# Preparing the projection weights at the start, reloading them at the handover, and gating the x1 loads by tile

## The chip, the cores and the metric

The kernel runs on all 8 cores of one Trainium2 chip. Each core takes two of the 16 sequences; no core talks to another. The metric is the device time in microseconds of the slowest core. Engine names: PE is TensorE, ACT ScalarE, DVE VectorE, POOL GpSimd, SP the sync engine. SP, ACT and POOL each issue DMAs in a queue of their own.

## The reference

One transformer layer in float32 over x of 16 x 2048 x 1024, cut to its core:

```
h   = layernorm(x)
q, k, v = split(h @ Wqkv + bqkv)
a   = (q @ k^T) / sqrt(1024) * mask          # decay inside 128-blocks, 1 between blocks
x1  = x + (softmax(a) @ v) @ Wproj + bproj
h2  = layernorm(x1)
y   = x1 + (silu(h2 @ wg^T) * (h2 @ wu^T)) @ wd^T    # wg, wu, wd: int32 * (1/127), hidden 3072
```

Wproj is 1024 x 1024, float32 (4 MB).

## The kernel before

Every engine's program is a list, written by `Plan.op` in the order of the Python text and played in that order by `Plan.play`. An operation waits for the tokens it is given, each a semaphore and a count. A DMA that increments a semaphore also waits for that semaphore's count so far (the `extra` of `Plan.op`), so DMAs that share a semaphore run one after the other, whatever queue they are in.

Values that enter matmuls are split in two bf16 halves, hi (a cast, on ACT) and lo (value less hi, on DVE).

Before the stages, POOL converts the feed-forward weights from int32 to bf16, DRAM to DRAM, in 48 DMAs of the one semaphore `g_cv` (L284, L286) into `wg_scr` and `wu_scr`. Beside that, SP loads Wqkv in 8 pieces of 128 rows into `wtmp` and `wtmp2`, and ACT and DVE split each into `wq_hi` and `wq_lo` (L296 to L303).

Stage A takes 8 blocks (`st`) of 512 tokens: load x (L328), statistics on ACT and DVE (L339, L346 and after), normalise on DVE into `xnA` (L373), transpose on PE (L384), split (L394, L398), then q, k (L434, L439) and v (L469, L473), each as sums of three matmul groups (L218). q, k and v go to DRAM scratch from ACT's queue (L481, L499). The buffers `wtmp` and `wtmp2` lie over `qf_*` and `kf_*`.

The handover: after stage A's last stores have landed (`endA`), SP loads Wproj in 8 pieces into `wptmp` and `wptmp2`, ACT casts each to `wp_hi` (L516) and DVE forms `wp_lo` (L519), each load waiting until its buffer is free. Behind these loads on SP stand `k_hi`, `k_lo` (L543, 4 MB each, one after the other), the first q tile (L566) and x tile (L577). POOL loads `v_hi` and `v_lo` (L554, 4 MB each). The first scores (L597) wait for q, k and all of wp.

Stage B runs over 32 query tiles of 128: scores, softmax, transpose (L647), attention times v (L683), projection with `wp_hi`, `wp_lo` (L740), residual, and the store of `x1t` to `x1_scr` from POOL (L764).

Stage C takes 8 blocks (`u`) of 512 tokens. For each of 24 hidden chunks SP loads 128 columns of wg and wu (L888, L893) into two alternating buffers; PE forms gate and up (L218), ACT and DVE form and split h. Then 4 down-projections (`j`) follow (L964); DVE adds the residual out of `x1A` into `outA` (L972), and ACT's queue stores y. `x1A` has two halves of 4 tiles, for odd and even blocks. At the start of block u, `emit_x1_loads(u + 1)` (L822) puts the 4 loads of the next block in SP's queue, ahead of the weight loads of block u. They all wait for one list, `x1_readers` of that half: the normalisations (`t_xn2`, L831) and the outputs (`t_oev`, L972) of block u - 1. The half is the one that block u - 1 used, so the list ends with the last output of block u - 1. For u = 0 the half is unused and the loads have no gate.

Of the kernel before, what the change touches and what calls it, by code (L numbers as in the profile page):

```python
# [8 lines left out]
BF16 = mybir.dt.bfloat16  # L9
# [3 lines left out]
OP = mybir.AluOpType  # L13
# [47 lines left out]
def build_program(B=2, S=2048, D=1024, H=3072):  # L61
    nc = bass.Bass("TRN2", target_bir_lowering=False)
    DC = D // 128
# [4 lines left out]
    NSUB = TA // 128  # L68
# [12 lines left out]
    wproj_h = nc.dram_tensor("wproj", [D, D], F32, kind="ExternalInput").ap()  # L81
# [10 lines left out]
    x1_scr = nc.dram_tensor("x1_scr", [B * S, D], F32, kind="Internal").ap()  # L92
    wg_scr = nc.dram_tensor("wg_scr", [HC, 128, DC, 128], BF16, kind="Internal").ap()
    wu_scr = nc.dram_tensor("wu_scr", [HC, 128, DC, 128], BF16, kind="Internal").ap()

    es = ExitStack()
    with es:
# [49 lines left out]
        vt_hi, o = at("vt_hi", 2 * D, BF16, o)  # L147
        vt_lo, o = at("vt_lo", 2 * D, BF16, o)
# [6 lines left out]
        if 2 * DC * TA * 2 >= 3 * D * 4:  # L155
            wtmp, _ = at("wtmp", 3 * D, F32, starts["qf_hi"])
            wtmp2, _ = at("wtmp2", 3 * D, F32, starts["kf_hi"])
            a_end = o
        else:
            wtmp, o = at("wtmp", 3 * D, F32, o)  # L160
            wtmp2, o = at("wtmp2", 3 * D, F32, o)
# [6 lines left out]
        wp_hi, o = at("wp_hi", DC * D, BF16, o)  # L168
        wp_lo, o = at("wp_lo", DC * D, BF16, o)
# [14 lines left out]
        wptmp, _ = at("wptmp", D, F32, starts["qt_hl"])  # L184
        wptmp2, _ = at("wptmp2b", D, F32, starts["a32"])
# [23 lines left out]
        plan = Plan(nc, es)  # L209
        P = plan.op  # L210

        def mm_group(psum_ap, pairs, waits, inc="te"):
            n = len(pairs)
            tok = None
            for i, (l, r) in enumerate(pairs):
# [8 lines left out]
            out=bq_sb[:, 0:16],  # L224
            in_=bqkv_h[0:2048].rearrange("(j p) -> p j", p=128),
            allow_slow_non_contiguous=True),
            inc="s_ld", dma=True)
        t_brow = P("sync", lambda e: e.dma_start(
            out=brow[0:1, 0:D],
            in_=bqkv_h[2048:3072].rearrange("(o d) -> o d", o=1)),  # L230
            inc="s_ld", dma=True)
        t_gam = P("sync", lambda e: e.dma_start(out=gam[:, :], in_=gamma_h[:, :]),
                  inc="s_ld", dma=True)
# [3 lines left out]
            out=ident[:], in_=ident[:], compare_op=OP.not_equal, fill=1.0,  # L237
            base=0, pattern=[[-1, 128]], channel_multiplier=1),
            waits=[t_id0], inc="gp")
# [4 lines left out]
                waits=[t_e0], inc="gp")  # L244
        t_on = P("vector", lambda e: e.memset(ones1[:, :], 1.0), inc="ve")
        t_lg = P("scalar", lambda e: e.activation(lg1[:, :], gam[:, :], AF.Ln),
                 waits=[t_gam], inc="sc")
        t_bc = []
        for hh in range(NH):
# [3 lines left out]
                waits=[t_on, t_brow], inc="te"))  # L253
        t_bvb = P("vector", lambda e: e.tensor_copy(bv_b[:, :], ps1[:, 0:D]),
                  waits=t_bc, inc="ve")
        t_brow2 = P("sync", lambda e: e.dma_start(
            out=brow[0:1, 0:D],
            in_=bproj_h[:].rearrange("(o d) -> o d", o=1)),
            waits=t_bc, inc="s_ld", dma=True)
        t_bc2 = []  # L260
        for hh in range(NH):
# [3 lines left out]
                waits=[t_brow2], inc="te"))  # L265
        t_bcl = P("tensor", lambda e: e.matmul(
            ps0[:, 0:1], ones1[:, :], lg1[:, :], start=True, stop=True),
            waits=[t_on, t_lg], inc="te")
        t_bpb = P("vector", lambda e: e.tensor_copy(bp_b[:, :], ps2[:, 0:D]),
                  waits=t_bc2, inc="ve")  # L270
        t_lgb = P("vector", lambda e: e.tensor_copy(lgb[:, :], ps0[:, 0:1]),
                  waits=[t_bcl], inc="ve")
        t_m0 = P("scalar", lambda e: e.activation(
            maskt[:], mask0[:], AF.Exp, scale=lgb[:, :]),
            waits=[t_e, t_lgb], inc="sc")
        t_mask = P("gpsimd", lambda e: e.affine_select(
            out=maskt[:], in_=maskt[:], compare_op=OP.is_ge, fill=0.0,
            base=0, pattern=[[-1, 128]], channel_multiplier=1),
            waits=[t_m0], inc="gp")
# [3 lines left out]
        for hc in range(HC):  # L283
            P("gpsimd", lambda e, hc=hc: e.dma_start(  # L284
                out=wg_scr[hc], in_=wgT_r[hc]), inc="g_cv", dma=True)
            P("gpsimd", lambda e, hc=hc: e.dma_start(  # L286
                out=wu_scr[hc], in_=wuT_r[hc]), inc="g_cv", dma=True)
        n_cv = plan.cnt["g_cv"]

        t_wsp = []  # L290
        prevs = {0: (None, None), 1: (None, None)}
        for dc in range(DC):
            hs = slice(dc * 3 * D, (dc + 1) * 3 * D)
# [13 lines left out]
            t_wsp += [ph, pl]  # L307
        t_wsp += [t_bvb, t_bpb, t_lgb]

        tr_done = {}  # L310
        t_store = {"q": None, "k": None, "v": None}
        t_vst = {}
        t_evqk_prev = {}
        t_evv_bank = {}
        t_xn = {}
# [187 lines left out]
        endA = plan.now("s_st", "te", "ve", "sc", "s_lx", "s_lw")  # L503

        t_wp = []
        wpv = {0: (None, None), 1: (None, None)}
        for dc in range(DC):
            par = dc % 2
            buf = wptmp if par == 0 else wptmp2
            hs = slice(dc * D, (dc + 1) * D)  # L510
            ph0, pl0 = wpv[par]
            t_l = P("sync", lambda e, dc=dc, buf=buf: e.dma_start(
                out=buf[:, :], in_=wproj_h[dc * 128:(dc + 1) * 128, :]),
                waits=endA + [ph0, pl0],
                inc="s_lw" if dc % 2 == 0 else "s_lw2", dma=True)
            ph = P("scalar", lambda e, hs=hs, buf=buf: e.copy(  # L516
                wp_hi[:, hs], buf[:, :]),
                waits=[t_l, wpv[(dc + 1) % 2][0]], inc="sc")
            pl = P("vector", lambda e, hs=hs, buf=buf: e.tensor_tensor(  # L519
                wp_lo[:, hs], buf[:, :], wp_hi[:, hs], OP.subtract),  # L520
                waits=[ph, wpv[(dc + 1) % 2][1]], inc="ve")
            wpv[par] = (ph, pl)
            t_wp += [ph, pl]

        t_exp = {}
        t_lastArt = {}
# [288 lines left out]
        def emit_x1_loads(u):  # L815
            if u >= NST or u in t_x1ld:
                return
            parU = u % 2
            gate = list(x1_readers[parU]) + ([("s_sx1", plan.cnt["s_sx1"])]
                                             if u == 0 else [])  # L820
            x1_readers[parU] = []
            t_x1ld[u] = [P("sync", lambda e, u=u, j=j, parU=parU: e.dma_start(  # L822
                out=x1A[:, (parU * NSUB + j) * D:(parU * NSUB + j + 1) * D],
                in_=x1_scr[u * TA + j * 128:u * TA + (j + 1) * 128, :]),
                waits=gate, inc="s_lx1", dma=True) for j in range(NSUB)]

        def emit_xn2(u, j):
            parU = u % 2
            col = (u * TA) // 128 + j
            t_xn2[(u, j)] = P("vector", lambda e, j=j, parU=parU, col=col:  # L830
                              e.tensor_scalar(  # L831
                                  xn2[:, :],
                                  x1A[:, (parU * NSUB + j) * D:
                                      (parU * NSUB + j + 1) * D],
                                  inv2[:, col:col + 1], ngm2[:, col:col + 1],
                                  OP.mult, OP.add),
                              waits=[t_x1ld[u][j], t2f, tr2_prev[0]],
                              inc="ve")
            x1_readers[parU].append(t_xn2[(u, j)])

        def emit_xn2_tr(u, j):
            parU = u % 2
# [25 lines left out]
        for u in range(NST):  # L868
# [76 lines left out]
            for j in range(NSUB):  # L945
                psd = ps1 if j % 2 == 0 else ps0[:, 0:1024]
                lastdn = None
                cnt = {h: 0 for h in range(NH)}
                for hx in (hf_hi, hf_lo):
                    for hc in range(HC):  # L950
                        lhs = hx[:, hc * TA + j * 128:hc * TA + (j + 1) * 128]
                        for half in range(NH):
                            cnt[half] += 1
                            first = cnt[half] == 1
                            last = cnt[half] == 2 * HC
                            w = ()
                            if first:
                                w = t_hev + [t_wd, t_oev.get((u, j - 2))]
                                if j % 2 == 1:
                                    w = w + t_gu_hist[u * HC + HC - 2] + \  # L960
                                        t_gu_hist[u * HC + HC - 1]
                            lastdn = P("tensor", lambda e, lhs=lhs, hc=hc,
                                       half=half, psd=psd, st=first, sp=last:
                                       e.matmul(  # L964
                                           psd[:, half * 512:(half + 1) * 512],
                                           lhs,
                                           wd_sb[:, hc * D + half * 512:
                                                 hc * D + (half + 1) * 512],
                                           start=st, stop=sp),
                                       waits=w, inc="te" if last else None)  # L970
                to = P("vector", lambda e, j=j, parU=parU, psd=psd:
                       e.scalar_tensor_tensor(  # L972
                           outA[:, (j % 2) * D:(j % 2 + 1) * D], psd[:, 0:D],
                           1.0 / 127.0,
                           x1A[:, (parU * NSUB + j) * D:
                               (parU * NSUB + j + 1) * D],
                           OP.mult, OP.add),
                       waits=[lastdn, t_ylast.get((u, j - 2)),
                              t_ylast.get((u - 1, j + 2))], inc="ve")
                x1_readers[parU].append(to)  # L980
                t_oev[(u, j)] = to
                ty = P("scalar", lambda e, s=s, t0=t0, j=j: e.dma_start(
                    out=y_h[s, t0 + j * 128:t0 + j * 128 + 128, :],
                    in_=outA[:, (j % 2) * D:(j % 2 + 1) * D]),
                    waits=[to], inc="s_sy", dma=True)
                t_ylast[(u, j)] = ty
# [62 lines left out]
```

How the kernel before makes its waits and increments, by code:

```python
    def play(self, engname, eng):  # L49
        seen = {}
        for fn, waits, incname, n in self.ops[engname]:
            for (s, v) in waits:
                if v > 0 and seen.get(s, 0) < v:
                    eng.wait_ge(self.sems[s], v)
                    seen[s] = v
            ins = fn(eng)
            if incname is not None:
                ins.then_inc(self.sems[incname], n)
```

## Time and profile before

| | us |
|---|---|
| median of the two runs | 6213.28 (6111.43 and 6315.14) |
| the profiled execution | 5542.9 |
| its span on the slowest core (core 3), first to last instruction | 5541.4 |
| spans of the eight cores | 5527.0 to 5541.4 |
| mean granted TensorE clock | 0.957 to 0.958 of full |
| PE busy (slowest core) | 4921.6, 89% |
| DVE busy | 1024.5, 18% |
| ACT busy | 698.5, 13% |
| POOL busy | 65.3, 1% |
| moved by DMA | 324.42 MB, mean 59 GB/s |

The profile is one execution, on its slowest core; times in its rows count from the first instruction of that core. A row of the timeline has the start, the busy time, the engine and line, the operation with its output and inputs, how many were merged, and in brackets how long the engine had been idle before and what released it. An engine name with q (SPq, POOLq) is the engine's sequencer, which issues DMAs.

### The profile page before, as it was taken

How to read it: one execution, taken by the hardware profiler on the slowest of the kernel's cores; microseconds unless marked ns; L12 is line 12 of the kernel's file. 1: busy time of each engine (PE TensorE's matmuls, PEld its weight loads, DVE VectorE, ACT ScalarE, POOL GpSimd, SP SyncE). 2: the span in 40 equal slices, each digit the busy share in tenths (PEclk: the TensorE clock that was granted, in tenths of full speed). 3: DMA queues.
4: the chain of work that ended last, by engine and by line, in shares of the span. 5: the costliest groups of instructions: out<-in, count | busy, mean ns of one | idle time of the engine just before them, and what ended most of it. 6: DMA issues, size and time to landing. Idle time of an engine off the chain costs nothing.

```text
span 5541.4 us, 54464 instructions; the slowest of 8 cores (5527.0 to 5541.4 us)
## 1 busy us (share of the span) xinstructions
PE 4921.6 (89%) x22794; PEld 2295.9 (41%) x22794; DVE 1024.5 (18%) x1281; ACT 698.5 (13%) x1056; POOL 65.3 (1%) x94
## 2 busy tenths in 40 slices
PE   2999999956999989998999977989898989898999
PEld 1444444423444444444444433434343434343444
DVE  3222222111111221112111121111111111111111
ACT  2111111110001110011100111111111111111110
POOL 1100000000000000000000000000000000000000
PEclk9999999978999999999999988999999999999999
DMA  7721111142000010401100024121212121212121
GB/s 157 108 71 61 61 61 61 46 128 92 23 23 23 23 35 23 145 23 27 31 23 23 23 49 108 42 80 42 81 42 80 43 79 42 80 42 80 50 69 38
DMA packets 252824, 324.42 MB, mean 59 GB/s; under 512 B 128676, under 2 KB 161444, under 8 KB 251558
## 3 DMA queue, kind: packets, MB, share of 16 engines
q1 hardware_dynamic: 143702, 201.38, 12.3%
q0 software_dynamic: 61776, 52.43, 5.0%
q10 hardware_dynamic: 47104, 67.12, 3.4%
q8 instruction: 184, 3.01, 0.2%
q14 instruction: 58, 0.48, 0.0%
HBM read 255.87 MB, written 96.47 MB: 64 GB/s over the span
## 4 chain that ended last, share of the span: by engine, by line
PE 85%; DMA 8%; DVE 4%; issue 2%; ACT 1%; DVEq 0%; SPq 0%; ACTq 0%; POOLq 0%
PE ps L218 40%; PE ps L683 13%; PE ps L964 12%; PE ps L597 12%; PE ps L740 6%; DMA x1A<-x_scr 2%; PE ps L647 1%; DVE x1t L751 1%; DVE x1t L747 1%; DMA k_scr<-kf_hi 1%; DMA q_scr<-qf_hi 1%; DMA q_scr<-qf_lo 1%; PE ps L384 1%; ACT aof_hi L714 1%; DMA wtmp<-wqkv 1%
## 5 line engine op out<-in xcount | busy, mean ns | idle before, releaser
L597 PE MATMUL ps<-k_hi,qt_hl 128*128 128x512 bf16 x2048 | 453.8, 380 | 104.0 <-issue 104.0
L218 PE MATMUL ps<-xn2f_hi,wgbuf 128*128 128x512 bf16 x1536 | 374.4, 388 | 136.5 <-DMA wubuf<-wu_scr 134.9
L218 PE MATMUL ps<-xn2f_lo,wgbuf 128*128 128x512 bf16 x1536 | 366.2, 381 | 0.0
L964 PE MATMUL ps<-wd_sb,hf_hi 128*128 128x512 bf16 x1536 | 346.8, 387 | 20.8 <-DVE hf_lo L929 20.8
L218 PE MATMUL ps<-xn2f_hi,wubuf 128*128 128x512 bf16 x1536 | 362.8, 379 | 0.0
L218 PE MATMUL ps<-xn2f_lo,wubuf 128*128 128x512 bf16 x1536 | 362.8, 379 | 0.0
L597 PEld LDWEIGHTS ps<-k_hi,qt_hl 128*128 128x128 bf16 x2048 | 200.6, 98 | 347.0 <-issue 106.4
L964 PE MATMUL ps<-wd_sb,hf_lo 128*128 128x512 bf16 x1536 | 336.7, 379 | 0.0
L922 DVE SCALAR_TENSOR_TENSOR h<-ps,sgb 128x512 f32<-128x512 f32 x192 | 132.8, 692 | 1027.2 <-PE ps L218 1027.2
L218 PEld LDWEIGHTS ps<-xn2f_hi,wgbuf 128*128 128x128 bf16 x1536 | 151.9, 99 | 319.9 <-issue 151.8
L683 PE MATMUL ps<-v_hi,at_hi 128*128 128x512 bf16 x1024 | 267.8, 427 | 0.0
L218 PE MATMUL ps<-xnf_hi,wq_hi 128*128 128x512 bf16 x1024 | 245.7, 383 | 18.2 <-DVE qf_lo L439 15.6
L918 ACT ACTIVATE sgb<-ps 128x512 f32<-128x512 f32 x192 | 114.6, 597 | 1099.3 <-PE ps L218 1099.3
L218 PE MATMUL ps<-xnf_lo,wq_hi 128*128 128x512 bf16 x1024 | 243.9, 381 | 0.0
L218 PE MATMUL ps<-xnf_hi,wq_lo 128*128 128x512 bf16 x1024 | 241.9, 379 | 0.0
L964 PEld LDWEIGHTS ps<-wd_sb,hf_hi 128*128 128x128 bf16 x1536 | 152.3, 99 | 211.4 <-issue 38.2
L218 PEld LDWEIGHTS ps<-xn2f_lo,wgbuf 128*128 128x128 bf16 x1536 | 151.5, 99 | 185.9 <-issue 8.3
L683 PE MATMUL ps<-v_hi,at_lo 128*128 128x512 bf16 x1024 | 226.2, 379 | 0.0
L597 PE MATMUL ps<-k_lo,qt_hl 128*128 128x512 bf16 x1024 | 226.2, 379 | 0.0
L683 PE MATMUL ps<-v_lo,at_hi 128*128 128x512 bf16 x1024 | 226.2, 379 | 0.0
L218 PEld LDWEIGHTS ps<-xn2f_hi,wubuf 128*128 128x128 bf16 x1536 | 150.3, 98 | 181.2
L218 PEld LDWEIGHTS ps<-xn2f_lo,wubuf 128*128 128x128 bf16 x1536 | 150.3, 98 | 181.2
(112 smaller groups left out, 3838.2 us busy)
## 6 DMA issues: line engine op xcount, KB each, us to landing
wgbuf<-wg_scr SPq DMA_DIRECT2D x192, 256.0 KB, 2.6
wubuf<-wu_scr SPq DMA_DIRECT2D x192, 256.0 KB, 2.9
xsA<-x SPq DMA_DIRECT2D x32, 512.0 KB, 3.8
qt_hl<-q_scr SPq DMA_DIRECT2D x32, 512.0 KB, 7.9
xres<-x SPq DMA_DIRECT2D x32, 512.0 KB, 5.1
x_scr<-x1t POOLq DMA_DIRECT2D x32, 512.0 KB, 7.3
x1A<-x_scr SPq DMA_DIRECT2D x32, 512.0 KB, 3.6
y<-outA ACTq DMA_DIRECT2D x32, 512.0 KB, 2.7
```

The costliest lines, as they stand in the source:

```text
L218: e.matmul(psum_ap, l, r, start=st, stop=sp),
L384: tr = P("tensor", lambda e, dc=dc: e.transpose(ps2[:, dc * 128:(dc + 1) * 128], xnA[:, dc * 128:(dc + 1) * 128], ident[:]), waits=([t_xn[ ...
L597: kb=kb, st=first, sp=last: e.matmul(ps0[:, kb * 512:kb * 512 + KW], lhs, kx[:, dc * S + kb * KW: dc * S + (kb + 1) * KW], start=st, stop=sp),
L647: tr = P("tensor", lambda e, kt=kt, q4=q4, pp=pp: e.transpose(ps2[:, pp + q4 * 128:pp + (q4 + 1) * 128], a32[:, kt * 128:(kt + 1) * 128], ...
L683: half=half, st=first, sp=last: e.matmul(ps1[:, half * 512:(half + 1) * 512], lhs, vx[:, kt * D + half * 512: kt * D + (half + 1) * 512], ...
L714: th = P("scalar", lambda e, r=r, pp=pp: e.copy(aof_hi[:, r * 512:(r + 1) * 512], ps2[:, pp:pp + 512]), waits=[tr], inc="sc")
L740: half=half, st=first, sp=last: e.matmul(ps1[:, half * 512:(half + 1) * 512], lhs, wx[:, dc * D + half * 512: dc * D + (half + 1) * 512], ...
L747: t_p1 = P("vector", lambda e: e.tensor_tensor(x1t[:, :], ps1[:, :], bp_b[:, :], OP.add), waits=[lastpj, t_bpb] + t_x1rd.get(g - 1, []), i ...
L751: t_p2 = P("vector", lambda e: e.tensor_tensor(x1t[:, :], x1t[:, :], xres[:, :], OP.add), waits=[t_p1, t_xld[g]], inc="ve")
L918: t_sg = P("scalar", lambda e, gbank=gbank: e.activation(sgb[:, :], gbank, AF.Silu, scale=1.0 / 127.0), waits=[tmm_g] + ([t_gu_prev[1]] if ...
L922: t_h = P("vector", lambda e, ubank=ubank: e.scalar_tensor_tensor(h32[:, :], ubank, 1.0 / 127.0, sgb[:, :], OP.mult, OP.mult), waits=[tmm_ ...
L964: e.matmul(psd[:, half * 512:(half + 1) * 512], lhs, wd_sb[:, hc * D + half * 512: hc * D + (half + 1) * 512], start=st, stop=sp),
```

## The change

Three edits. One: Wproj is loaded by POOL in 8 pieces of 512 KB behind the conversions, split by ACT and DVE behind Wqkv's split and ahead of stage A's statistics, in the buffers `wtmp`, `wtmp2` and `vt_hi`, `vt_lo`, and stored by POOL as bf16 to a new scratch `wp_scr` (two stores of 256 KB for each piece, on one semaphore `g_wps`). The first uses of those buffers in stage A wait for the last readers. Two: at the handover the 8 loads with their casts and subtractions are gone; `wp_hi` is loaded whole (2 MB) by SP and `wp_lo` by POOL, each at the place in its queue ahead of k or v. Three: the x1 load of tile j for block u waits for the normalisation and the output of tile j of block u - 2 alone, instead of all readers of the half.

```diff
--- before.py
+++ after.py
@@ -92,6 +92,7 @@
     x1_scr = nc.dram_tensor("x1_scr", [B * S, D], F32, kind="Internal").ap()
     wg_scr = nc.dram_tensor("wg_scr", [HC, 128, DC, 128], BF16, kind="Internal").ap()
     wu_scr = nc.dram_tensor("wu_scr", [HC, 128, DC, 128], BF16, kind="Internal").ap()
+    wp_scr = nc.dram_tensor("wp_scr", [2, DC, 128, D], BF16, kind="Internal").ap()
 
     es = ExitStack()
     with es:
@@ -307,9 +308,39 @@
             t_wsp += [ph, pl]
         t_wsp += [t_bvb, t_bpb, t_lgb]
 
+        t_wpsp_last = None
+        wp_rd = {0: None, 1: None}
+        wpprev = {0: (None, None), 1: (None, None)}
+        wpst = {0: None, 1: None}
+        wq_last = [t_wsp[2 * DC - 2], t_wsp[2 * DC - 1]]
+        for dc in range(DC):
+            par = dc % 2
+            buf = wtmp if par == 0 else wtmp2
+            vslice = slice(par * 1024, par * 1024 + 1024)
+            ph0, pl0 = wpprev[par]
+            t_l = P("gpsimd", lambda e, dc=dc, buf=buf: e.dma_start(
+                out=buf[:, 0:D], in_=wproj_h[dc * 128:(dc + 1) * 128, :]),
+                waits=[ph0, pl0] + wq_last, inc="g_lw", dma=True)
+            ph = P("scalar", lambda e, buf=buf, vslice=vslice: e.copy(
+                vt_hi[:, vslice], buf[:, 0:D]),
+                waits=[t_l, wpst[par]], inc="sc")
+            pl = P("vector", lambda e, buf=buf, vslice=vslice: e.tensor_tensor(
+                vt_lo[:, vslice], buf[:, 0:D], vt_hi[:, vslice], OP.subtract),
+                waits=[ph], inc="ve")
+            tst = None
+            for l, srcv in ((0, vt_hi), (1, vt_lo)):
+                tst = P("gpsimd", lambda e, dc=dc, l=l, srcv=srcv,
+                        vslice=vslice: e.dma_start(
+                            out=wp_scr[l, dc], in_=srcv[:, vslice]),
+                        waits=[pl], inc="g_wps", dma=True)
+            wpprev[par] = (ph, pl)
+            wpst[par] = tst
+            wp_rd[par] = pl
+            t_wpsp_last = tst
+
         tr_done = {}
-        t_store = {"q": None, "k": None, "v": None}
-        t_vst = {}
+        t_store = {"q": wp_rd[0], "k": wp_rd[1], "v": None}
+        t_vst = {(0, -2): t_wpsp_last, (0, -1): t_wpsp_last}
         t_evqk_prev = {}
         t_evv_bank = {}
         t_xn = {}
@@ -503,24 +534,13 @@
         endA = plan.now("s_st", "te", "ve", "sc", "s_lx", "s_lw")
 
         t_wp = []
-        wpv = {0: (None, None), 1: (None, None)}
-        for dc in range(DC):
-            par = dc % 2
-            buf = wptmp if par == 0 else wptmp2
-            hs = slice(dc * D, (dc + 1) * D)
-            ph0, pl0 = wpv[par]
-            t_l = P("sync", lambda e, dc=dc, buf=buf: e.dma_start(
-                out=buf[:, :], in_=wproj_h[dc * 128:(dc + 1) * 128, :]),
-                waits=endA + [ph0, pl0],
-                inc="s_lw" if dc % 2 == 0 else "s_lw2", dma=True)
-            ph = P("scalar", lambda e, hs=hs, buf=buf: e.copy(
-                wp_hi[:, hs], buf[:, :]),
-                waits=[t_l, wpv[(dc + 1) % 2][0]], inc="sc")
-            pl = P("vector", lambda e, hs=hs, buf=buf: e.tensor_tensor(
-                wp_lo[:, hs], buf[:, :], wp_hi[:, hs], OP.subtract),
-                waits=[ph, wpv[(dc + 1) % 2][1]], inc="ve")
-            wpv[par] = (ph, pl)
-            t_wp += [ph, pl]
+        for (dst, l, eng, sem) in ((wp_hi, 0, "sync", "s_lw"),
+                                   (wp_lo, 1, "gpsimd", "g_lw")):
+            t_wp.append(P(eng, lambda e, dst=dst, l=l: e.dma_start(
+                out=dst.rearrange("p (c d) -> p c d", c=DC),
+                in_=wp_scr[l].rearrange("c p d -> p c d")),
+                waits=endA + [("g_wps", plan.cnt["g_wps"])],
+                inc=sem, dma=True))
 
         t_exp = {}
         t_lastArt = {}
@@ -816,13 +836,12 @@
             if u >= NST or u in t_x1ld:
                 return
             parU = u % 2
-            gate = list(x1_readers[parU]) + ([("s_sx1", plan.cnt["s_sx1"])]
-                                             if u == 0 else [])
-            x1_readers[parU] = []
+            g0 = [("s_sx1", plan.cnt["s_sx1"])] if u == 0 else []
             t_x1ld[u] = [P("sync", lambda e, u=u, j=j, parU=parU: e.dma_start(
                 out=x1A[:, (parU * NSUB + j) * D:(parU * NSUB + j + 1) * D],
                 in_=x1_scr[u * TA + j * 128:u * TA + (j + 1) * 128, :]),
-                waits=gate, inc="s_lx1", dma=True) for j in range(NSUB)]
+                waits=g0 + [t_xn2.get((u - 2, j)), t_oev.get((u - 2, j))],
+                inc="s_lx1", dma=True) for j in range(NSUB)]
 
         def emit_xn2(u, j):
             parU = u % 2
@@ -836,7 +855,6 @@
                                   OP.mult, OP.add),
                               waits=[t_x1ld[u][j], t2f, tr2_prev[0]],
                               inc="ve")
-            x1_readers[parU].append(t_xn2[(u, j)])
 
         def emit_xn2_tr(u, j):
             parU = u % 2
@@ -977,7 +995,6 @@
                            OP.mult, OP.add),
                        waits=[lastdn, t_ylast.get((u, j - 2)),
                               t_ylast.get((u - 1, j + 2))], inc="ve")
-                x1_readers[parU].append(to)
                 t_oev[(u, j)] = to
                 ty = P("scalar", lambda e, s=s, t0=t0, j=j: e.dma_start(
                     out=y_h[s, t0 + j * 128:t0 + j * 128 + 128, :],
```

## Rows read from the trace of the kernel before

**Rows 1.** The page's 40 equal slices of the span, tenths of PE busy.
```profile
PE   2999999956999989998999977989898989898999
```

**Rows 2.** The page's chain that ended last, shares of the span by engine.
```profile
PE 85%; DMA 8%; DVE 4%; issue 2%; ACT 1%; DVEq 0%; SPq 0%; ACTq 0%; POOLq 0%
```

**Rows 3.** Timeline of ACT after block 0; PE's waits in stage A (total, times, longest).
```profile
271.61 2.42 ACT L434 ACTIVATE qf_hi<-ps,bq_sb 128x512 bf16<-128x512 f32 x4 [25.57 <-DMA k_scr<-kf_hi]
...
PE ps L218 <- DVE qf_lo L439: 15.6, 7, 7.2
```

**Rows 4.** Timeline of POOL: the 1st, 15th, 19th, 30th and 48th conversion.
```profile
18.30 1.04 POOL L284 DMA_DIRECT2D wg_scr<-wgT  x1 [0.30 <-issue]
...
110.40 0.83 POOL L284 DMA_DIRECT2D wg_scr<-wgT  x1 [4.29 <-DMA wu_scr<-wuT]
...
135.51 0.83 POOL L284 DMA_DIRECT2D wg_scr<-wgT  x1 [4.25 <-DMA wu_scr<-wuT]
...
192.12 0.83 POOL L286 DMA_DIRECT2D wu_scr<-wuT  x1 [4.22 <-DMA wg_scr<-wgT]
...
297.13 0.84 POOL L286 DMA_DIRECT2D wu_scr<-wuT  x1 [4.12 <-DMA wg_scr<-wgT]
```

**Rows 5.** Timeline from the last Wqkv piece to stage A's first matmul.
```profile
72.97 3.36 DVE L303 TENSOR_TENSOR wq_lo<-wtmp,wq_hi 128x3072 bf16<-128x3072 f32 x1 [3.31 <-ACT wq_hi L300]
...
85.82 1.22 DVE L346 TENSOR_REDUCE sumA_v<-xsA 128x1 f32<-128x1024 f32 x1 [3.69 <-DMA xsA<-x]
...
90.78 0.81 DVE L373 TENSOR_SCALAR xnA<-xsA,stA 128x1024 f32<-128x1024 f32 x1
...
112.74 3.57 PE L218 MATMUL ps<-xnf_hi,wq_hi 128*128 128x512 bf16 x8 [2.58 <-DVE xnf_lo L398]
```

**Rows 6.** Casts of wproj; a lone POOL store in the chain; DMA issues with median landing.
```profile
1210.05 1.04 ACT L516 CAST wp_hi<-wptmp 128x1024 bf16<-128x1024 f32 x1 [28.58 <-DMA wptmp<-wproj]
1211.20 1.23 DVE L519 TENSOR_TENSOR wp_lo<-wptmp,wp_hi 128x1024 bf16<-128x1024 f32 x1 [28.93 <-ACT wp_hi L516]
...
3300.43 3.32 DMA x_scr<-x1t
...
x_scr<-x1t POOLq DMA_DIRECT2D x32, 512.0 KB, 7.3
...
v_scr<-vt_hi ACTq DMA_DIRECT2D x32, 256.0 KB, 2.1
```

**Rows 7.** Timeline of the handover from stage A to stage B.
```profile
1205.24 0.33 SPq L512 DMA_DIRECT2D wptmp<-wproj  x1
...
1205.79 1.19 POOL L554 DMA_DIRECT2D v_hi<-v_scr  x1 [907.81 <-DMA k_scr<-kf_lo]
...
1234.88 0.48 SPq L543 DMA_DIRECT2D k_hi<-k_scr  x1
...
1264.22 0.38 SPq L543 DMA_DIRECT2D k_lo<-k_scr  x1
...
1284.82 8.43 PE L597 MATMUL ps<-k_hi,qt_hl 128*128 128x512 bf16 x32 [104.02 <-issue]
```

**Rows 8.** Its DMA: best window (PEclk, DMA share, GB/s last); all from 1200 to 1300.
```profile
1255.00:1260.00 5.00, 0.00 (x0) 0.00 (x0) 0.00 (x0) 0.00 (x0) 0.00 (x0) 0.50 1.00 355
...
DMA packets 8560, 23.07 MB, mean 231 GB/s; under 512 B 2288, under 2 KB 3312, under 8 KB 8560
```

**Rows 9.** Stage C: x1 loads at blocks 1 and 6 (timeline); chain and PE at block 1.
```profile
3622.35 11.66 SPq L822 DMA_DIRECT2D x1A<-x_scr  x4
...
5008.34 12.45 SPq L822 DMA_DIRECT2D x1A<-x_scr  x4
...
3622.35 4.74 DMA x1A<-x_scr
...
3630.43 3.19 DMA x1A<-x_scr
...
3638.68 3.57 PE L218 MATMUL ps<-xn2f_hi,wgbuf 128*128 128x512 bf16 x8 [17.86 <-DMA wubuf<-wu_scr]
```

**Rows 10.** The chain at the start of block 7, from its last output on.
```profile
5283.90 1.24 DVE outA L972
...
5285.27 24.77 PE ps L218 x114
```

## The prediction

> **What bounds the kernel now.** I read four views. The page's 40 slices come first [rows 1]: TensorE (PE) is at nine tenths nearly everywhere; the holes are slice 1 (2 tenths), slices 9 and 10 (5 and 6), where the projection stage hands over to attention, and single 8s in the last third. The chain that ended last says the same in sums [rows 2]: 85% PE, 8% DMA. So the change can win only in the holes, at most that 8%, and can lose wherever it makes a new one. Then I read three stretches of the timeline: the GpSimd queue from the start, the handover, and the start of each feed-forward block.
>
> One other reading matters: an engine's queue runs in its written order. At the end of the first block of tokens ScalarE stood 25.57 us behind its own DMA issues, with four finished groups waiting to be evicted, and PE waited 7.2 us for that eviction's second half [rows 3]. ScalarE did not pass a waiting instruction.
>
> **Part 1, wproj prepared at the start.** Eight loads and sixteen stores are added on POOL, behind the 48 conversions that are already there, and eight casts (ACT) and eight subtractions (DVE) are added ahead of the first statistics. The conversions share one semaphore, so each waits for the one before. The first issues at 18.30, the 15th at 110.40, the 48th at 297.13 [rows 4]. Now they are hidden: PE starts its work at 112.74 [rows 5] and needs the converted weights only in the last stage. After the change the first wproj load stands behind all 48, the first wproj cast on ACT waits for that load, and behind that cast stand all statistics, evictions and, through them, every matmul. Behind the wait on DVE stand the sums and normalisations; on SP the x loads of block 0 are out already, those of block 1 wait for the normalisation. Nothing hides the wait.
>
> When does the 48th conversion issue? From the 19th (135.51) to the 30th (192.12) are 11 intervals of 5.15 us, with little beside them. With PE's stage not running, the rest goes at that pace: 110.40 + 33 x 5.15 = 280.4. The upper bound is 297.1 as now.
>
> Then one piece of wproj. Load of 512 KB: the nearest rows are the POOL store of 512 KB, 3.32 us alone and 7.3 in the median beside other traffic [rows 6]; 4.0 taken, since it overlaps the store of the piece before. Cast 1.04 and subtraction 1.23 [rows 6], each with 0.1 of handing over, and 0.1 to POOL. First store, 256 KB, must land, since the second waits on the same semaphore: 2.1 when ACT issues such a one, 3.32 for twice the size from POOL [rows 6]; 2.8 taken. Second store: only its issue, 0.65, since the next load doesn't wait for it. Sum 4.0 + 1.14 + 1.33 + 0.1 + 2.8 + 0.65 = 10.0 us for each piece; two buffers don't help, since POOL carries all of it in one order.
>
> The first load issues at 280.4 + 0.8 = 281.2 and shares the engines with the last conversion (2 us more). The eighth issues at 281.2 + 2 + 7 x 10 = 353.2, lands at 357.2, its subtraction ends at 359.7. Then four sums on DVE of 1.22 (5.0 with gaps) to 364.7; from the end of the last sum (85.82 + 1.22 = 87.04) to the first normalisation (90.78) were 3.7, from there to PE's first matmul (112.74) 22.0 [rows 5]: 364.7 + 3.7 + 22.0 = 390.4. **PE starts 278 us later.** Bounds: with load 3.3 and store 2.1 a piece takes 8.6, and the delay is 265; with conversions to 297.1 and 7.3 for load and store a piece takes 17.8, and the delay is 351. I take 278, since nothing but the conversions moves then.
>
> For such a piece the Trainium skill, "DMA: Bandwidth & Descriptors", section "Anatomy of one DMA", gives 2.0 us plus bytes over 436 GB/s for a POOL DMA, so 3.2 us for the load and 2.6 for the store. By it a piece would be 9.0 and the delay about 268, inside my bounds.
>
> A small return: the 7.2 us that PE waited after block 0 came while conversions shared the engines with the q and k stores. The seven such waits sum to 15.6, the other six average 1.4 [rows 3]. With the conversions done, 7.2 becomes 1.4: -6.
>
> **Part 2, the handover.** Now SP sends eight wproj loads, interleaved with casts, and can issue k_hi only at 1234.88, 29.6 us after the first (1205.24) [rows 7]; k_lo waits for k_hi (1264.22), and PE starts at 1284.82. Eight casts and subtractions and the loads' ping-pong go away. It looks like 29.6 us. But the new loads bring the same bytes (two of 2 MB in bf16 for 4 MB in f32), and v_hi and v_lo (8 MB) run at the same time on POOL. The stretch moved 23.07 MB, of which 1.05 is a store that was landing, and reached 355 GB/s at its best [rows 8]. The other 22.0 MB took from 1205.2 to about 1283, 78 us at 283 GB/s; at 355 they would take 62. The k loads will be out earlier, but with wp and v in equal parts beside them. I take 70 us: -8. Bounds: 0 if nothing is gained, -30 if the whole staging vanishes and v takes nothing from k.
>
> The rule that speaks against this part is in the Trainium skill, "DMA: Bandwidth & Descriptors", section "Issuing engines are not separate DMA queues": DMAs from SP and GpSimd run on the same 16 engines and interleave, so wp_lo on GpSimd adds no bandwidth. What the trace has is in accord: the whole stretch, with loads from both at once, moved 283 GB/s, and no window went over 355. By that rule the gain lies between 0 and 16; were the queues separate, it would be the 30.
>
> **Part 3, x1 loads by tile.** At the start of blocks 1 to 6 all four x1 loads of the next block wait for the last output of the block before, and each for the one before; the weight loads stand behind them on SP. Six such groups, of 11.66 to 12.88 us, 74.0 in sum [rows 9]; less 0.32 each for the last issue, 72.1 from the first issue to the last. PE was idle 17.86 us at the first. Afterwards three of four go out under the down-projections j = 1 to 3, and only the fourth stands after the last output. Blocks 0 and 7 don't change: block 0's loads are ungated in both, and block 7 has none, where PE resumed 1.4 us after the last output began [rows 10]. Against it: the fourth load and the weights then share the engines with the y store. The first x1 load of such a group, beside that store, took 4.74, the third 3.19 [rows 9]: 1.5 us each, 9 in sum. **-63.** Bounds: -54 (3 us lost at each); -84 if the shorter pause also keeps the clock up (8 matmuls took 3.57 after it [rows 9]; after block 7's short pause 114 took 24.77, so 8 took 1.74 [rows 10]: some 2 us at each of six).
>
> **Sum.** 278 - 6 - 8 - 63 = +201 us. The profiled execution took 5542.9 us (span 5541.4): 5744, +3.6%. The two runs took 6111 and 6315, median 6213, 670 more than the profiled one; its rows can't say why. All four terms are DMA and queue time, not matmul time, so I carry the difference over as it is: 6213 + 201 = **6414 us**, +3.2%. About 2% either way, 111 us on the profile and 124 on the runs, is what a measurement can tell from no change.
>
> **The rivals.**
> A, not slower: wproj goes round the conversions. If the first wproj load didn't have to wait for them, the chain would start when DVE is free of wqkv, 72.97 + 3.36 = 76.3, the eighth would land at 76.3 + 2 + 70 + 4 = 152.3, its subtraction end at 154.9, PE start at 154.9 + 30.7 = 185.6, 73 late. The net is 73 - 77 = -4: 5539, or 6209 on the runs. For it: nothing in the data ties wproj to the conversions. Against: POOL's queue is one, and each conversion waits on the one before. The point that decides: a delay under 77 wins, under 77 + 124 = 201 it can't be told from none. Chance 4%.
> B, the prologue is hidden: ACT and DVE pass the waiting casts. PE starts at 112.7, net -77: 5466, or 6136, -1.2%. Against it is the 25.57 us on ACT [rows 3]. Chance 1%; faster by 2% would need the bounds of parts 2 and 3 as well (30 + 84 + 6 = 120).
> C, slower still: each POOL DMA takes its loaded 7.3 us, as the median of 32 x_scr stores does. Delay 351, net 351 - 77 = +274: 5817, or 6487. For it: POOL's 512 KB DMAs mostly took that. Against: those ran beside loads of x and q, here there is nothing. Chance 12%.
> D, the returns are at their largest (6 + 30 + 84) over the least delay (265): +145, 5688, or 6358. For it: PE did wait 29.6 us for staging at the handover. Against: the bytes are the same, and after a pause PE begins at its slow level. Chance 7%.
>
> **How the numbers follow.** My forecast has 75%, C 12%, D 7%: together 94% slower by over 2%. A has 4% and B 1%: 5% within 2%. B with the largest returns has the last 1%, faster. The likeliest one's own range is 6359 to 6500. The two runs stand 102 us either side of their median, so the range that should hold the time 8 times in 10 is 6270 to 6540: down to D less 90, up to C and 50.
>
> **What would show it.** First: the first matmul of stage A (L218) near 390 instead of 112.74, ACT idle before its first wproj cast for some 210 us, and released by the wproj load. Near 186 is A; near 460 is C. Second: no wproj loads at the handover and k_hi issued beside wp_hi, but landing late, about 40 us after; PE starts some 70 to 75 us after the first load, not 80. Third: the pause at blocks 1 to 6 is about 7.5 us for 17.9, with three x1 loads inside the down-projection. The prediction is wrong if POOL's order isn't what holds the first cast, or if the conversions speed up much once stage A is out of the way.

## The result and the profile after

The changed kernel is slower: ratio 1.0357 to the kernel before, 95% interval 1.0253 to 1.0462. The profiled execution took 5757.76 us (span 5756.2) after 5542.9 (5541.4): 214.8 us more, where 201 were forecast. The medians over all runs are 5832.41 (11 runs, 5750.61 to 6527.35) and, for the kernel before, 6022.79 (10 runs, 5539.72 to 6550.52). They can't be compared as they stand, since in many executions of either kernel the four cores of one die, or of both, are granted less TensorE clock (0.79 to 0.94 in the kernel before, for 0.957) and set the time (one took 6090.73 with 0.86 on one die, while the other die, at 0.957, was done in 5542.2), so the ratio is made of executions without that. The forecast of 6414 us for the runs, range 6270 to 6540, was wrong for the median: 5832.

The page after: PE's slices, then the busy row.

```profile
PE   0029999999289998998998997799999999999999
...
PE 4917.2 (85%) x22794; PEld 2295.6 (40%) x22794; DVE 1024.3 (18%) x1281; ACT 698.5 (12%) x1056; POOL 79.1 (1%) x119
```

PE is as busy as before (4917.2 us for 4921.6). The hole in slice 1 [rows 1] is nearly three slices wide (397 us; a slice is now 144). The start, from the timelines of POOL, ACT, DVE and PE of the changed kernel; it answers to [rows 4] and [rows 5]:

```profile
282.80 0.84 POOL L287 DMA_DIRECT2D wu_scr<-wuT  x1 [4.08 <-DMA wg_scr<-wgT]
283.55 0.67 POOL L321 DMA_DIRECT2D wtmp<-wproj  x1
...
295.63 0.54 POOL L321 DMA_DIRECT2D wtmp<-wproj  x1
302.97 0.54 POOL L333 DMA_DIRECT2D wp_scr<-vt_hi  x1 [6.80 <-DVE vt_lo L327]
305.84 0.54 POOL L333 DMA_DIRECT2D wp_scr<-vt_lo  x1 [2.33 <-DMA wp_scr<-vt_hi]
306.42 0.54 POOL L321 DMA_DIRECT2D wtmp<-wproj  x1
...
360.81 0.54 POOL L321 DMA_DIRECT2D wtmp<-wproj  x1
...
289.21 1.04 ACT L324 CAST vt_hi<-wtmp 128x1024 bf16<-128x1024 f32 x1 [213.57 <-DMA wtmp<-wproj]
...
375.41 0.81 DVE L404 TENSOR_SCALAR xnA<-xsA,stA 128x1024 f32<-128x1024 f32 x1
...
397.07 3.26 PE L219 MATMUL ps<-xnf_hi,wq_hi 128*128 128x512 bf16 x8 [2.58 <-DVE xnf_lo L429]
```

The last conversion issues, the first wproj load follows at once, ACT has stood 213.57 us for it, eight pieces pass, and PE's first matmul of stage A comes at 397.07 for 112.74.

The handover, timelines of SP, POOL and PE of the changed kernel, in answer to [rows 7]:

```profile
1482.76 0.38 SPq L539 DMA_DIRECT2D wp_hi<-wp_scr  x1
1483.19 0.57 SPq L563 DMA_DIRECT2D k_hi<-k_scr  x1
1483.36 0.92 POOL L539 DMA_DIRECT2D wp_lo<-wp_scr  x1 [1111.82 <-DMA k_scr<-kf_lo]
1484.27 1.16 POOL L574 DMA_DIRECT2D v_hi<-v_scr  x1
1529.45 0.36 SPq L563 DMA_DIRECT2D k_lo<-k_scr  x1
...
1565.50 4.85 PE L617 MATMUL ps<-k_hi,qt_hl 128*128 128x512 bf16 x11 [108.06 <-issue]
```

Three windows of it, in answer to [rows 8] (PEclk, DMA share and GB/s are the last three):

```profile
1495.00:1501.00 6.00, 0.00 (x0) 0.00 (x0) 0.00 (x0) 0.00 (x0) 0.00 (x0) 0.50 1.00 308
...
1525.00:1530.00 5.00, 0.00 (x0) 0.00 (x0) 0.00 (x0) 0.00 (x0) 0.00 (x0) 0.50 0.22 88
1530.00:1535.00 5.00, 0.00 (x0) 0.00 (x0) 0.00 (x0) 0.00 (x0) 1.15 (x1) 0.50 0.52 161
```

k_hi goes out 0.4 us after the first load for 29.6 us before, and takes 46.2 us to land for 29.3. `k_hi` and `v_hi` land at almost the same time, `k_lo` and `v_lo`, which wait for them, are issued only then, and the rate falls to 88 and 161 GB/s in between. Scores start 82.7 us after the first load for 79.6.

Stage C: PE's waits for the weights, of the changed kernel and then of the kernel before (total, times, longest).

```profile
PE ps L219 <- DMA wubuf<-wu_scr: 71.2, 7, 22.5
```

```profile
PE ps L218 <- DMA wubuf<-wu_scr: 134.9, 7, 23.1
```

The chain of the changed kernel at its first x1 load and at block 1, in answer to [rows 9], and the timeline of SP and PE there:

```profile
3586.32 4.72 DMA x1A<-x_scr
...
3902.81 0.32 SPq L840
3903.28 0.33 SPq L906
3903.70 5.55 DMA wubuf<-wu_scr
```

```profile
3840.57 62.56 SPq L840 DMA_DIRECT2D x1A<-x_scr  x4
...
3909.49 3.21 PE L219 MATMUL ps<-xn2f_hi,wgbuf 128*128 128x512 bf16 x8 [8.21 <-DMA wubuf<-wu_scr]
```

The four x1 loads (L840) are spread over 62.56 us, most of the down-projection, instead of 11.66 us behind it. One of them still stands between the last output and the weight loads, and PE is idle 8.21 us for 17.86. The timeline of the kernel before has its first x1 load at

```profile
3303.82 0.33 SPq L822 DMA_DIRECT2D x1A<-x_scr  x1
```

With it, the first rows of each stage cut the span into the terms of the forecast:

| stretch | before | after | difference | forecast |
|---|---|---|---|---|
| to the first matmul of stage A | 112.74 | 397.07 | +284.3 | +278 |
| from there to the first load of the handover | 1092.5 | 1085.7 | -6.8 | -6 |
| handover, first load to scores | 79.6 | 82.7 | +3.2 | -8 |
| stage B, to the first x1 load | 2019.0 | 2020.8 | +1.8 | 0 |
| stage C, to the end | 2237.6 | 2169.9 | -67.7 | -63 |
| sum | | | +214.8 | +201 |

### The profile page after: what moved, and what is told of

Its sections match the earlier page's. It is cut to its first block, busy times and chain, and to the rows that moved or that the text cites. A ratio compares the mean times of both kernels' runs of the same rounds, so it can differ in the third digit from the quotient of the medians.

```text
span 5756.2 us, 54479 instructions; the slowest of 8 cores (5740.6 to 5756.2 us)
## 1 busy us (share of the span) xinstructions
PE 4917.2 (85%) x22794; PEld 2295.6 (40%) x22794; DVE 1024.3 (18%) x1281; ACT 698.5 (12%) x1056; POOL 79.1 (1%) x119
## 4 chain that ended last, share of the span: by engine, by line
PE 82%; DMA 10%; DVE 3%; issue 2%; ACT 1%; DVEq 0%; SPq 0%; ACTq 0%; POOLq 0%; POOL 0%
PE ps L219 38%; PE ps L703 12%; PE ps L982 12%; PE ps L617 12%; PE ps L760 6%; DMA wg_scr<-wgT 2%; DMA wu_scr<-wuT 2%; PE ps L667 1%; DMA x1A<-x_scr 1%; DMA k_hi<-k_scr 1%; DVE x1t L771 1%; DVE x1t L767 1%; PE ps L415 1%; DMA wubuf<-wu_scr 1%; DMA wtmp<-wproj 1%
## 5 line engine op out<-in xcount | busy, mean ns | idle before, releaser
L415 PE MATMUL ps<-ident,xnA 128*128 128x128 f32 x256 | 41.4, 315 | 386.4 <-DVE xnA L404 386.4
L982 PEld LDWEIGHTS ps<-wd_sb,hf_lo 128*128 128x128 bf16 x1536 | 150.3, 98 | 181.2
```

The lines of the kernel that those rows point to most:

```text
L415: tr = P("tensor", lambda e, dc=dc: e.transpose(ps2[:, dc * 128:(dc + 1) * 128], xnA[:, dc * 128:(dc + 1) * 128], ident[:]), waits=([t_xn[ ...
L982: e.matmul(psd[:, half * 512:(half + 1) * 512], lhs, wd_sb[:, hc * D + half * 512: hc * D + (half + 1) * 512], start=st, stop=sp),
```

## The experiments

### x1_only: the third edit alone

```diff
-            x1_readers[parU] = []
...
-                waits=gate, inc="s_lx1", dma=True) for j in range(NSUB)]
+                waits=g0 + [t_xn2.get((u - 2, j)), t_oev.get((u - 2, j))],
+                inc="s_lx1", dma=True) for j in range(NSUB)]
```

> The kernel before with the x1 loads gated by tile and nothing else. If the x1 gate is worth what PE's waits for the weight loads say (134.9 us before, 71.2 after, so 63.7), the span is 5541 - 64 = 5477, the six pauses at blocks 1 to 6 last about 8 us for 17.9, and the timed ratio to before is 0.988. Rival: the gain of the changed kernel's last stage came from something else (its higher granted clock, 0.965 for 0.957): then the span stays at 5541 within 10.

Measured: ratio 0.9886 (0.9844 to 0.9929), so about 1% faster, span 5471.2. PE's waits for the weights:

```profile
PE ps L218 <- DMA wubuf<-wu_scr: 70.2, 7, 22.5
```

64.7 us less, as much as in the changed kernel. The rival falls: the gate is worth its waits. It also shows what the other two edits cost together, 5756.2 - 5471.2 = 285 us, which the gain of the third partly hides in the changed kernel.

### conv_behind: no conversion ahead of wproj

```diff
-        for hc in range(HC):
-            P("gpsimd", lambda e, hc=hc: e.dma_start(
-                out=wg_scr[hc], in_=wgT_r[hc]), inc="g_cv", dma=True)
...
             t_wpsp_last = tst
...
+        for hc in range(0, HC):
+            P("gpsimd", lambda e, hc=hc: e.dma_start(
+                out=wg_scr[hc], in_=wgT_r[hc]), inc="g_cv", dma=True)
...
```

> The changed kernel with all 48 conversions moved behind the wproj pieces in POOL's list. If the conversions ahead of the first load are what holds PE, the first load issues at about 76 when Wqkv is split, a piece takes 10.8, the first stage A matmul stands at about 189 instead of 397, and the span is 5756 - 208 + up to 8 for conversions beside stage A = 5548 to 5556, so about the kernel before (ratio 1.00). Rival: the wproj chain itself or the casts in ACT's queue cost the time whatever stands ahead of them on POOL: then PE still starts past 300.

Measured: ratio 1.0017 (1.0001 to 1.0033), span 5551.7. POOL and PE:

```profile
74.17 0.75 POOL L315 DMA_DIRECT2D wtmp<-wproj  x1 [55.99 <-DVE wq_lo L298]
...
185.78 3.26 PE L219 MATMUL ps<-xnf_hi,wq_hi 128*128 128x512 bf16 x8 [2.58 <-DVE xnf_lo L430]
...
347.04 3.57 PE L219 MATMUL ps<-xnf_hi,wq_hi 128*128 128x512 bf16 x8 [8.56 <-DVE qf_lo L471]
```

The first load waits for the split of Wqkv and no more; PE starts 211 us earlier than in the changed kernel, within 4 us of the expectation. The position in POOL's list carries 204.5 us of the 285 (5756.2 - 5551.7). The other 80 remain: PE still starts 73 us later than the 112.74 of the kernel before, behind the pieces themselves. The last row is the wait after block 0 (below, on stage A's small return).

### conv_half: 24 conversions ahead, 24 behind

```diff
-        for hc in range(HC):
+        for hc in range(0, HC // 2):
...
             t_wpsp_last = tst
...
+        for hc in range(HC // 2, HC):
```

> The changed kernel with 24 conversions ahead of the wproj pieces and 24 behind them. The 24th conversion issued at 159.9 in the changed kernel, the 48th at 282.8. If each conversion ahead costs its own 5.1 us, PE starts 123 us earlier, at 274, and the span is 5756 - 123 + up to 5 = 5633 to 5638. Rival, that the price is one for having any conversion ahead: PE starts near 397 as with all 48.

Measured, in one profiled execution: span 5627.1, 6 below the expected range; PE starts at 276.8 for 274.

```profile
164.55 0.83 POOL L287 DMA_DIRECT2D wu_scr<-wuT  x1 [4.32 <-DMA wg_scr<-wgT]
165.29 0.67 POOL L320 DMA_DIRECT2D wtmp<-wproj  x1
...
276.75 3.15 PE L219 MATMUL ps<-xnf_hi,wq_hi 128*128 128x512 bf16 x7 [2.58 <-DVE xnf_lo L435]
```

With 48, 24 and 0 conversions ahead PE starts at 397.1, 276.8 and 185.8. The later 24 cost 120.3 us, 5.01 each, their own pace. The earlier 24 cost 91.0, since they run beside the split of Wqkv until 74.

### chain_on_sp: the same pieces on another queue

```diff
-            t_l = P("gpsimd", lambda e, dc=dc, buf=buf: e.dma_start(
+            t_l = P("sync", lambda e, dc=dc, buf=buf: e.dma_start(
...
-                waits=[ph0, pl0] + wq_last, inc="g_lw", dma=True)
+                waits=[ph0, pl0] + wq_last, inc="s_lw3", dma=True)
...
-                tst = P("gpsimd", lambda e, dc=dc, l=l, srcv=srcv,
+                tst = P("sync", lambda e, dc=dc, l=l, srcv=srcv,
```

> The changed kernel with the eight wproj loads and sixteen stores issued by SP instead of POOL; the 48 conversions stay ahead on POOL. If POOL's list order is what holds the first load, the first load issues at about 75, beside the conversions. A piece took 10.8 on POOL alone and should take 10 to 13 beside conversions, so the split ends at 160 to 185; the x loads of block 0 now stand behind the last stores (4 x 5, partly under the split), so PE starts at 205 to 230 and the span is 5756 - 170 to 190 = 5565 to 5585. Rival: the conversions hold the pieces through the DMA engines and not through the list: then the pieces stretch far beyond 13 and PE starts past 300.

Measured, in one profiled execution: span 5566.0, with all 48 conversions still ahead on POOL. The first two and the last of the eight loads, the first x load, and PE:

```profile
79.36 0.33 SPq L321 DMA_DIRECT2D wtmp<-wproj  x1
...
88.30 0.38 SPq L321 DMA_DIRECT2D wtmp<-wproj  x1
...
161.66 0.33 SPq L321 DMA_DIRECT2D wtmp<-wproj  x1
...
175.97 47.85 SPq L359 DMA_DIRECT2D xsA<-x  x6
...
223.79 1.44 PE L219 MATMUL ps<-xnf_hi,wq_hi 128*128 128x512 bf16 x3 [2.58 <-DVE xnf_lo L429]
```

Seven pieces take 82.3 us, 11.8 each, beside the conversions, and PE starts at 223.8 for 397.1. So the conversions hold the first load through the list. That doesn't show that pieces and conversions leave each other alone: from load to load the first piece took 8.9 us and the seventh 14.2, and a conversion beside them 6.4 in the mean for 5.1 in the changed kernel. It also shows that the queue alone is no cure: against x1_only this kernel still loses 95 us (5566.0 - 5471.2), because nothing hides the pieces at the start (PE starts 111 us later than in the kernel before).

### v_after_k: what fills the handover

```diff
-        emit_v(0, endA)
+        emit_v(0, endA + [t_kvld[0][1]])
```

> The changed kernel with v_hi and v_lo waiting until k_lo has landed. If the handover is bound by bytes that scores do not need (v beside k), 12.6 MB of wp and k at about 310 GB/s take 41 us, with the gap between k_hi and k_lo about 46: PE starts scores about 47 to 50 us after the first load instead of 82.7, and the span is 33 us less, 5723, with no new wait of attention for v. Rival: POOL's and SP's loads do not slow each other and something else ends the handover: then it stays near 82.

Measured, in one profiled execution: span 5720.4, 36 us under the changed kernel. SP, POOL and PE:

```profile
1479.49 0.38 SPq L539 DMA_DIRECT2D wp_hi<-wp_scr  x1
...
1510.16 0.36 SPq L563 DMA_DIRECT2D k_lo<-k_scr  x1
...
1527.09 1.16 POOL L574 DMA_DIRECT2D v_hi<-v_scr  x1 [46.09 <-DMA k_lo<-k_scr]
...
1529.91 9.52 PE L617 MATMUL ps<-k_hi,qt_hl 128*128 128x512 bf16 x31 [74.89 <-issue]
...
1564.38 7.69 PE L703 MATMUL ps<-v_hi,at_hi 128*128 128x512 bf16 x31
```

Scores start 50.4 us after the first load on this core, 47.8 in the mean of the eight (78.1 in the changed kernel), and attention times v (the last row) doesn't wait. In the changed kernel, in which the staging of wproj is gone, the bytes of v beside those of k and wp held the handover.

### wp_rows: another layout of the scratch, not settled

```diff
-    wp_scr = nc.dram_tensor("wp_scr", [2, DC, 128, D], BF16, kind="Internal").ap()
+    wp_scr = nc.dram_tensor("wp_scr", [2, 128, DC, D], BF16, kind="Internal").ap()
```

> The changed kernel with the scratch of wproj laid out so that each partition's 8 pieces lie in one row of 16 KB, instead of 8 rows of 2 KB. If the shape of the wp loads is what keeps the handover at 300 to 320 GB/s instead of 335 to 355, the first phase (wp and k_hi to landing, 46.2 us) falls to 41 to 43 and PE starts 78 us after the first load for 82.7. Rival: the rate is that of all loads together, whatever the rows: no change within 2 us.

Its whole time (5994.09 us) can't be compared; the handover, in which PE does nothing, can be read: 72.1 us in the mean of eight cores, k_hi 38.5 to 42.1 us to landing. That is 6 less than the changed kernel. But chain_on_sp, whose handover loads are those of the changed kernel, also has 72.2. The means of the kernels with the two new loads are 78.1, 76.2 (conv_behind), 75.5 (conv_half) and 72.2, those with the eight old ones 76.6 (before) and 73.7 (x1_only). The layout can't be told from that scatter, and neither can the second edit.

The scatter goes with how far apart the eight cores issue their first handover load. Where they lie within 6 or 7 us the means are 76.6 and 78.1 (before and changed), within 9 us 76.2 and 75.5, within 14 and 16 us 73.7 and 72.2 (x1_only and chain_on_sp). In wp_rows they lie 214 us apart. That cores which load at the same time slow each other fits these single executions, but no experiment here shows it, and it is a rival for the whole gain of wp_rows.

### k_first: loads in the order of need

The kernel before with the third edit, nothing added at the start, and a handover in the order in which the data is needed: k, q, x, then v, then wproj. Its pieces go through `x1t` and `sqA` and are split during the first attention times v and the second scores.

```diff
-                w = (t_qld[g] + t_kvld[s] + t_wp +
+                w = (t_qld[g] + t_kvld[s] +
...
-        emit_v(0, endA)
+        emit_v(0, endA + [t_kvld[0][1]])
...
+            if g == 0:
+                emit_wproj()
```

> The kernel before, with x1 gated by tile, and a new handover: k_hi, k_lo, q and x first, v after k_lo, and the eight wproj pieces after that, through x1t and sqA, split while PE does the first attention times v and the second scores; scores no longer wait for wproj, the projection does. Nothing is added at the start. If bytes ahead of k bound the handover, k's 8 MB take about 31 us (15.0 and 15.8 when little runs beside) and PE starts scores about 36 us after the first load instead of 79.6: 44 us less. With the 64 of x1 the span is 5541 - 108 = 5433, ratio 0.981. Rival: v or wproj then come too late, and PE waits the 40 us at the first attention times v or the first projection: span 5477, ratio 0.988.

Measured: ratio 0.9799 (0.9775 to 0.9822), span 5443.3: about 2% faster than the kernel before, 313 us under the profiled execution of the changed one, and 10 us above the expected 5433.

```profile
1207.17 0.38 SPq L543 DMA_DIRECT2D k_hi<-k_scr  x1
1224.26 0.38 SPq L543 DMA_DIRECT2D k_lo<-k_scr  x1
...
1245.18 9.87 PE L597 MATMUL ps<-k_hi,qt_hl 128*128 128x512 bf16 x32 [62.95 <-DMA qt_hl<-q_scr]
...
1282.61 9.93 PE L683 MATMUL ps<-v_hi,at_hi 128*128 128x512 bf16 x32 [2.39 <-DMA v_lo<-v_scr]
...
1306.94 1.04 ACT L516 CAST wp_hi<-sqA 128x1024 bf16<-128x1024 f32 x1 [1.60 <-DMA sqA<-wproj]
...
1329.73 3.61 PE L742 MATMUL ps<-wp_hi,aof_hi 128*128 128x512 bf16 x16 [1.78 <-DVE aof_lo L719]
```

Scores start 38.0 us after the first load (36.0 in the mean of the eight cores, as expected; 76.6 before). v costs 2.39 us at the first attention times v, which was not expected, and the last cast ends 22 us before the projection needs it. The rival falls. Against x1_only the new order is worth 28 us (5471.2 - 5443.3), for a handover shorter by 37.7 in the mean of the cores (73.7 - 36.0). Of the difference, 2.4 is the wait for v and 4.9 are longer waits for the weights in stage C (75.1 for 70.2).

## Why the prediction was right on the profile and wrong on the runs

**The mechanism of part 1** was right and its size nearly so. The list order of POOL held the first load (conv_behind, conv_half, chain_on_sp). Term by term: the last conversion issued at 282.80 (280.4 forecast, at 5.15 us each; they ran at 4.9 to 5.5). From load to load a piece took (360.81 - 295.63) / 6 = 10.86 (10.0 forecast). In the second piece, load to cast took 4.4 for 4.0, cast, subtraction and handing over 2.97 for 2.57, first store to second 2.87 for 2.8, and second store to next load 0.58 for 0.65. The last conversion came 2.4 us late, the pieces took 5.3 longer from first load to eighth (77.3 for 72), and the end was 0.9 shorter: 6.8 in sum, and PE starts at 397.07 for 390.4. From the first normalisation to the first matmul, which is part of that end, stood 21.7 us for the 22.0 taken. The prediction's other estimate, 9.0 us for a piece, was further off (its terms give a delay of about 270, not 268).

**The small return of stage A** came, 6.8 us for 6, in part by luck. This is PE's wait after block 0 in the changed kernel:

```profile
551.97 1.89 PE L219 MATMUL ps<-xnf_hi,wq_hi 128*128 128x512 bf16 x8 [2.19 <-DVE qf_lo L470]
```

The wait fell from 7.21 us to 2.19 (1.4 forecast), and the eight matmuls behind it took 1.89 us for 3.57, which the forecast didn't count. That the conversions made the wait shows in conv_behind, where they run beside stage A again: 8.56 us.

**Part 2** had the right doubt and still too much gain: 8 us forecast, 3.2 lost on the slowest core, 1.5 in the mean of the eight (78.1 - 76.6), and nothing that can be told from the scatter of six kernels. The step of this part that failed is the value of 70 us taken inside the bounds: it let the stretch move at 314 GB/s, which neither handover reached over its whole length. The same bytes moved in the same time. Windows near 308 GB/s, and the dip to 88 and 161 between the first and the second loads, are what holds it under that in the changed kernel; the kernel before has such a dip too, and its best window moved 361 GB/s, not 355 as the prediction reads it, which changes no term:

```profile
1260.00:1265.00 5.00, 0.00 (x0) 0.00 (x0) 0.00 (x0) 0.00 (x0) 0.00 (x0) 0.50 0.41 169
1265.00:1270.00 5.00, 0.00 (x0) 0.00 (x0) 0.00 (x0) 0.00 (x0) 0.00 (x0) 0.50 0.58 200
...
1275.00:1280.00 5.00, 0.00 (x0) 0.00 (x0) 0.00 (x0) 0.00 (x0) 0.00 (x0) 0.50 1.03 361
```

v_after_k shows which bytes could have been left for later. Why the loaded windows stayed at 302 to 322 GB/s in the changed kernel's first phase is open; the layout was tried and didn't settle it.

**Part 3** was right: 63.7 us less waiting for the weights, 63 forecast, and x1_only has the same alone. The gap was 8.2 us at block 1 for 7.5 forecast; the weight load before it took 5.55 us, beside the y store, for 3.87. The stage became 67.7 us shorter. Of the other 4 us some 2 are the first eight matmuls behind the six gaps, 3.21 us for 3.57 at block 1; the rest wasn't traced. So the shorter pause did not keep the clock up, as the bound of 84 would have it (1.74 us for eight).

**The rivals.** A was refuted as a description, but conv_behind and chain_on_sp built its condition: PE at 185.8 and 223.8, where A said 185.6. (The 0.2 us of conv_behind is luck: its first load went out 2.1 us earlier, and its seven pieces took 75.4 us for 70.) B fell with the 213.57 us on ACT. C fell with the 10.86 us of a piece, D with the handover. The 94% on slower by over 2% were rightly placed. That 214.8 came for 201 owes only a little to errors that cancel: the four terms were off by 6.3, -0.8, 11.2 and -4.7 us, and stage B, taken as unchanged, by 1.8.

**The step that failed is the last one of the sum**: "I carry the difference over as it is: 6213 + 201". The difference was right to 14 us, the base was not. I had a profiled execution of 5542.9 and two runs of 6111 and 6315, wrote that the rows can't say why they lie 670 us apart, and then treated the 670 as a property of the kernel, and the 102 us between the two runs as their whole spread. What the runs showed in its place: the kernel before takes anything from 5539.72 to 6550.52 us in ten runs, so the profiled execution was a usual value near the lower end and the two runs were draws from the upper part (what lengthened those two is not on record). With 5542.9 as the base the forecast was 5744, and the eleven runs of the changed kernel begin at 5750.61, with their median at 5832. More runs would not have mended the base: the median of the ten, 6022.79, gives 6224, since the changed kernel's median came out under the one of the kernel before although its profiled execution took 214.8 us more. With two bases of which nothing says which holds, the range had to reach from one to the other, down to about 5700.

## What to carry to other kernels

Work that is added at the start stood here in front of everything, on each engine whose list it entered; before moving it there, find what is ahead of its first DMA in that queue's list and multiply by the pace of that queue's rows. Where transfers overlapped in a bound stretch, the order in which bytes are needed was worth more than fewer or earlier issues: v behind k gave 30 us, the removal of all staging nothing that could be told. And two runs that lie far from the profiled execution are no base for an absolute forecast: forecast the difference, and let the range span both bases.

## What the runs showed of the hardware

A store of 256 KB from POOL took 2.87 us until the next one could issue, where I had only one of twice the size (3.32) and one from ACT (2.1) to go by; the middle was right.

DMAs that run at the same time slow each other. Small serial ones did so in part: with 24 loads and stores on SP beside the conversions on POOL (chain_on_sp), a conversion took 6.4 us for 5.1. The pieces took 8.9 us first and 14.2 last; what they take on SP with nothing beside them was not measured. Loads of 4 MB share the rate: in the mean of eight cores k_hi took 44.0 us beside v and wp (changed kernel), 28.9 beside wp (v_after_k) and 16.2 alone (k_first).

After a pause of 2.2 us eight 128x512 matmuls took 1.89 us at a granted clock of 1.00, TensorE's upper level of 2.4 GHz (changed kernel, 552.0 to 553.8). After 7.2 us they took 3.57 (kernel before, 0.50 from 273.3 to 275.3) and after 8.2 us 3.21 (changed kernel, 0.50 from 3909.5 to 3911.5), at or near the lower level of 1.2 GHz.
